# An expert list of 48 places, three per expert, weight loads in pieces through three buffers, and two transposes moved to TensorE

**Trace summary.** How to read it: one execution, slowest core, us unless ns; L and a number is a source line. 1 busy time by engine, 2 the same in 40 slices (tenths; PEclk the granted TensorE clock), 3 DMA queues, 4 the chain that set the end, 5 groups by cost and what they waited for, 6 DMA issues and landing times.

```text
span 1621.5 us, 46257 instructions; the slowest of 8 cores (1566.8 to 1621.5 us)
## 1 busy us (share of the span) xinstructions
PE 1151.3 (71%) x19474; PEld 860.5 (53%) x19474; DVE 810.8 (50%) x2011; ACT 502.7 (31%) x1205; POOL 295.8 (18%) x312
## 2 busy tenths in 40 slices
PE   0289797778778898646249869989758966955930
PEld 0066565556556666434237647868546755743710
DVE  1066575556566677444435525555524633631538
ACT  0045353344434454322023313333312311311310
POOL 1010011001111111110322313322312311310125
PEclk9989898889889999867579989999978978986975
DMA  9712612111111111491393999997998998899189
GB/s 169 156 22 45 128 46 45 31 35 48 42 42 35 32 38 36 88 144 52 59 177 62 167 172 161 174 222 136 196 210 148 183 179 163 147 172 190 47 292 341
DMA packets 73992, 195.96 MB, mean 121 GB/s; under 512 B 44912, under 2 KB 45424, under 8 KB 66752
## 3 DMA queue, kind: packets, MB, share of 16 engines
q0 software_dynamic: 29344, 136.23, 48.0%
q1 hardware_dynamic: 44448, 56.77, 11.6%
HBM read 671.29 MB, written 33.44 MB: 435 GB/s over the span
## 4 chain that ended last, share of the span: by engine, by line
PE 45%; DMA 20%; DVE 13%; issue 9%; another core or an unknown queue 6%; ACT 5%; SPq 2%; POOL 1%; ACTq 0%; DVEq 0%; POOLq 0%
PE pb L845 8%; DMA sa_gu<-wgu,wpi_i 8%; PE pb L847 8%; PE pb L866 8%; PE pb L666 6%; PE pb L674 3%; DMA sc_gu<-wgu,wpi_i 3%; DMA sc_dn<-wd,wdi_i 3%; DMA sb_gu<-wgu,wpi_i 2%; DMA wv_sb<-wv 2%; PE pb L578 2%; DVE tt L930 2%; SPq L364 2%; PE pb L556 2%
## 5 line engine op out<-in xcount | busy, mean ns | idle before, releaser
L1262 DVE TENSOR_SCALAR g<-pb,bias_f 128x128 bf16<-128x128 f32 x376 | 105.5, 343 | 297.6 <-PE pb L845 297.6
L1434 ACT ACTIVATE u<-pb,bias_f 128x128 bf16<-128x128 f32 x376 | 107.5, 369 | 406.2 <-PE pb L847 406.2
L845 PE MATMUL pb<-hxT,sa_gu 128*128 128x128 bf16 x1024 | 136.5, 235 | 74.5 <-DMA sa_gu<-wgu,wpi_i 73.1
L930 DVE TENSOR_TENSOR tt<-pb,tt 128x512 bf16<-128x512 f32 x160 | 109.5, 685 | 99.0 <-PE pb L578 86.8
L845 PEld LDWEIGHTS pb<-hxT,sa_gu 128*128 128x128 bf16 x1024 | 109.3, 107 | 80.3 <-issue 79.0
L845 PE MATMUL pb<-hxT,sc_gu 128*128 128x128 bf16 x1024 | 126.0, 226 | 30.6 <-DMA sc_gu<-wgu,wpi_i 30.2
L459 POOL TENSOR_TENSOR tt<-mt,idrep 128x512 bf16<-128x512 bf16 x32 | 36.8, 1151 | 585.4 <-DVE mt L984 585.4
L1330 ACT ACTIVATE mm<-pb 128x512 bf16<-128x512 f32 x160 | 95.1, 594 | 150.3 <-PE pb L556 132.8
L847 PE MATMUL pb<-hxT,sa_gu 128*128 128x128 bf16 x1024 | 136.5, 235 | 2.9 <-issue 2.9
L845 PE MATMUL pb<-hxT,sb_gu 128*128 128x128 bf16 x960 | 114.6, 223 | 17.5 <-DMA sb_gu<-wgu,wpi_i 17.5
L847 PE MATMUL pb<-hxT,sc_gu 128*128 128x128 bf16 x1024 | 126.0, 226 | 0.0
(11 more groups left out here) (212 smaller groups left out, 2380.6 us busy)
## 6 DMA issues: line engine op xcount, KB each, us to landing
oed<-outst SPq DMA_DIRECT2D x47, 256.0 KB
x<-x SPq DMA_DIRECT2D x16, 512.0 KB, 5.6
xsp<-x SPq DMA_DIRECT2D x16, 512.0 KB, 15.0
sc_gu<-wgu POOLq DMA_DIRECT2D x2, 2048.0 KB
hs<-h2b SPq DMA_DIRECT2D x16, 256.0 KB, 2.6
sa_gu<-wgu POOLq DMA_DIRECT2D x2, 2048.0 KB
sa_gu<-xsp SPq DMA_DIRECT2D x8, 512.0 KB, 7.2
out<-sa_gu SPq DMA_DIRECT2D x8, 512.0 KB
```

Source lines behind the costliest of these rows:

```text
L845: mg = pe.matmul(psum[2 * g][:, f * EW:(f + 1) * EW], gu_w[st_][:, w0:w0 + 128], rhs, start=first, stop=last)
L930: ve.tensor_tensor(out=acc, in0=psum[BC][:, :], in1=acc, op=ALU.add)._wait_ge(s_Tm, lvl(t, k, sub) + 1).then_inc(s_Te, 1)
L1262: ve.tensor_scalar(out=g1[g][:, f * EW:(f + 1) * EW], in0=psum[2 * g][:, f * EW:(f + 1) * EW], scalar1=bias_f[n % 2][:, 4 * g + f:4 * g + ...
L1434: ac.activation(out=u1[g][:, f * EW:(f + 1) * EW], in_=psum[2 * g + 1][:, f * EW:(f + 1) * EW], func=AF.Identity, bias=bias_f[n % 2][:, 8 ...
```

**Starting point.**

| | before |
|---|---|
| time, median of 3 runs | 1615.83 us (1612.58 to 1623.47) |
| profiled execution: its time, span of its slowest core (core 5) | 1623.01 us, 1621.5 us |
| spans of the 8 cores | 1596.8, 1591.1, 1566.8, 1590.9, 1604.4, 1621.5, 1606.0, 1614.2 us |
| core 5: PE, VectorE, ScalarE busy | 71%, 50%, 31% of the span |
| core 5: software DMA queue | 136.23 MB, 48.0% of 16 engines' span |
| core 0, core 2: software DMA queue | 142.52 MB, 136.23 MB |
| core 5: first gate matmul, last down matmul of the experts | 803.4 us, 1554.0 us |
| core 5: median from issue to landing, wk, wv, wq | 17.4, 31.0, 44.0 us |
| core 5: PE's waits for gathered weights, 800 to 1540 us | 152 us in 24 waits of up to 19.3 us |

**Task.**

```python
# x: (8, 2048, 1024); 16 heads of 64; 16 experts, two per token
x = x + delta_net(layernorm(x))      # chunked delta rule, four 1024x1024 projections
t = layernorm(x)
logits = t @ Wg.T + bg
top_vals, top_idx = top_k(logits, 2)
rw = softmax(top_vals)
# for each of a token's two experts e:
gu = t @ Wgu[e] + bgu[e]             # 1024 -> 2048
gate, up = min(gu[::2], 7), clip(gu[1::2], -7, 7)
y_e = ((up + 1) * gate * sigmoid(1.702 * gate)) @ Wd[e] + bd[e]
x = x + sum(rw[e] * y_e)
```

**Change tried.** The list has 48 places, three for each expert (`PER`), and is walked from 0 to 47; an expert with two tiles has an empty third place. If any expert needs more than three tiles (`most`), the dense layout comes back through the index. The three buffers hold one expert each in rotation, by `tile // 3 % 3`. Expert 1 is loaded during the attention half in place of expert 15. Expert 2 and those behind it are loaded in three pieces, one per step, the first once the gate and up matmuls have left the buffer; the gathers that check places two and three of an expert stay. Tiles 0 and 1 of the attention half are transposed by TensorE through PSUM, with one copy by ScalarE and one by VectorE, and the loads of x wait for wk and wv in SyncE's queue before the third tile's DMA transpose. The diff is cut; what is left out renames buffers or recounts semaphores.

```diff
@@ -19,10 +19,10 @@
 NT = T // 128
 NC8 = 8
 NXS = 8
-XG = ((0, 1), (1, 2), (2, 4), (4, 8))
 EW = 128
-LA, LB, LC = 16, 15, 16
-NTL = LA + LB + LC
+PER = 3
+NBUF = 3
+NTL = PER * E
 NH2 = 2
 NHB = 8
 BIG = 1.0e6
@@ -30,16 +30,14 @@
 
 def walk():
 
-    order = [(0, 0, 0), (1, 0, NTL - 1)]
-    for k in range(LB):
-        order += [(0, k + 1, k + 1), (1, k + 1, NTL - 2 - k), (2, k, LA + k)]
-    following = [None] * NTL
-    for n, (st, _, _) in enumerate(order):
-        for m in range(n + 1, NTL):
-            if following[n] is None and order[m][0] == st:
-                following[n] = m
-    return order, following
-
+    steps = sorted((PER * e + k, e, k) for e in range(E) for k in range(PER))
+    order = [PER * e + k for _, e, k in steps]
+    step_of = {tile: n for n, tile in enumerate(order)}
+    piece_at = {n: (PER * (NBUF - 1), n) for n in range(PER)}
+    for e in range(E - NBUF):
+        for w in range(PER):
+            piece_at[step_of[PER * e + PER - 1] + 1 + w] = (PER * (e + NBUF), w)
+    return order, step_of, piece_at
 
 
 def build():
...
 
         def loads_before(n):
 
-            st_, r, _ = order[n]
-            return r + (1 if st_ == 2 else 2)
+            group, k = order[n] // PER, order[n] % PER
+            return group // NBUF * PER + k + (1 if group % NBUF == NBUF - 1 else 2)
+
+        def buf(tile):
+
+            return tile // PER % NBUF
...
-            for n, (lo, hi) in enumerate(XG):
-                if n >= 2:
-                    sp.wait_ge((d_wk, d_wv)[n - 2], 16)
+            def first_x(lo, hi):
                 for t in range(lo, hi):
                     sp.dma_start(out=xs(t), in_=xr[:, t, :]).then_inc(d_x[t], 16)
+            first_x(0, 2)
             sp.wait_ge(s_cst, 4)
-            sp.dma_start(out=tab_d.rearrange("(p k) c -> p (k c)", p=128), in_=u_sb).then_inc(d_pre, 16)
+            sp.dma_start(out=tab_d.rearrange("(p k) c -> p (k c)", p=128), in_=u_sb).then_inc(d_tab, 16)
 
             def turn(t):
                 sp.wait_ge(s_lnv, 5 * t + 5)
-                if t >= 2:
-                    sp.wait_ge(s_q, 2 * (t - 1))
+                sp.wait_ge(s_q, 2 * (t - 1))
...
                 sp.dma_start(out=xsp_d[t * 128:(t + 1) * 128, :], in_=xs(t)).then_inc(d_sp[t % NXS], 16)
-            turn(0)
-            turn(1)
+            sp.wait_ge(d_wk, 16)
+            first_x(2, 4)
+            sp.wait_ge(d_wv, 16)
+            first_x(4, NXS)
             for i in range(0, NT + 2):
...
                 if i == 1:
-                    load_gu(1, E - 1)
+                    load_gu(1, 1)
                 if i >= 3:
...
-            gp.wait_ge(s_wix, 6)
-            for st_ in range(2):
+            gp.wait_ge(s_wix, 5)
+
+            def check_first(st_):
                 for done in (d_g0, d_g1, d_dn):
                     gp.wait_ge(done[st_], 16)
-            for n in (0, 1, 4):
                 for h in range(2):
-                    gather_gu(n, h)
-                gather_dn(n)
+                    gather_gu(PER * st_, h)
+                gather_dn(PER * st_)
+            check_first(0)
+            check_first(1)
             for n in range(4, NHB):
                 gather_h(n)
             for n in range(NTL):
+                if n in piece_at:
+                    tile, w = piece_at[n]
+                    last = step_of[tile - PER * NBUF + PER - 1] if tile >= PER * NBUF else None
+                    if last is not None:
+                        if w < 2:
+                            gp.wait_ge(s_up, 2 * last + w + 1)
+                        else:
+                            gp.wait_ge(s_dn, last + 1)
+                    if w < 2:
+                        gather_gu(tile, w)
+                    else:
+                        gather_dn(tile)
                 if n >= 1 and n - 1 + NHB < NTL:
                     gp.wait_ge(s_xp, n)
                     gather_h(n - 1 + NHB)
-                if following[n] is not None:
+                if order[n] % PER < PER - 1:
                     for h in range(2):
                         gp.wait_ge(s_up, 2 * n + h + 1)
-                        gather_gu(following[n], h)
-                if n >= 1 and following[n - 1] is not None:
+                        gather_gu(order[n] + 1, h)
+                if n >= 1 and order[n - 1] % PER < PER - 1:
                     gp.wait_ge(s_dn, n)
-                    gather_dn(following[n - 1])
+                    gather_dn(order[n - 1] + 1)
...
+            def h_transpose(t):
+                if t == 1:
+                    pe.wait_ge(s_qe, 1)
+                transpose8(BP0, hst[t], s_lnv, 5 * t + 5, s_hT)
...
                     if f < NT:
-                        if s == 1:
+                        if s == 0 and f < 2:
+                            h_transpose(f)
+                        elif s == 1:
                             if f == 0:
                                 pe.wait_ge(d_wk, 16)
-                            pe.wait_ge(d_hT[f % 2], 32 * (f // 2 + 1))
+                            if f < 2:
+                                pe.wait_ge(s_hTk, 2 * f + 2)
+                            else:
+                                pe.wait_ge(d_hT[f % 2], 32 * (f // 2))
                             pe.wait_ge(s_Gm, 4 * f)
...
-                if t >= 2:
-                    ve.wait_ge(d_hT[t % 2], 32 * (t // 2))
+                if 2 <= t < 4:
+                    ve.wait_ge(s_hT, t - 1)
+                elif t >= 4:
+                    ve.wait_ge(d_hT[t % 2], 32 * (t // 2 - 1))
...
+            def h_keep(t):
+                ve.tensor_copy(hft[t][:, :, 128:192], hft[t][:, :, 0:64]
+                               )._wait_ge(s_hTk, 2 * t + 1).then_inc(s_hTk, 1)
...
+            def h_keep(t):
+                ac.activation(out=hft[t][:, :, 0:128],
+                              in_=psbf[BP0][:, 0:D].rearrange("p (c w) -> p c w", w=128), func=AF.Copy
+                              )._wait_ge(s_hT, t + 1).then_inc(s_hTk, 1)
...
-            nt, tend, tbase = [cnt3[:, E * w:E * (w + 1)] for w in range(3)]
+            nt, cb, tbase = [cnt3[:, E * w:E * (w + 1)] for w in range(3)]
...
+            ve.tensor_reduce(out=most[:, 0:1], in_=nt, axis=AX.X, op=ALU.max).then_inc(s_ix, 1)
+            ve.tensor_reduce(out=cb, in_=grid(E), axis=AX.X, op=ALU.add)._wait_ge(s_ix, 3).then_inc(s_ix, 1)
+            ve.tensor_scalar(out=most[:, 1:2], in0=most[:, 0:1], scalar1=float(PER), scalar2=None, op0=ALU.is_le
+                             )._wait_ge(s_ix, 4).then_inc(s_ix, 1)
+            ve.tensor_tensor(out=tbase, in0=iota_3, in1=cb, op=ALU.subtract)._wait_ge(s_ix, 5).then_inc(s_ix, 1)
+            ve.wait_ge(s_ix, 7)
+            ve.scalar_tensor_tensor(out=tbase, in0=tbase, scalar=most[:, 1:2], in1=cb, op0=ALU.mult, op1=ALU.add
+                                    ).then_inc(s_ix, 1)
+            ve.wait_ge(s_ix, 8)
+            ve.tensor_tensor(out=grid(NTL), in0=tbase.unsqueeze(1).to_broadcast([128, NTL, E]),
                              in1=iota_n.unsqueeze(2).to_broadcast([128, NTL, E]), op=ALU.is_le).then_inc(s_ix, 1)
-            ve.tensor_reduce(out=widx, in_=grid(NTL), axis=AX.X, op=ALU.add)._wait_ge(s_ix, 6).then_inc(s_ix, 1)
-            ve.tensor_scalar(out=et, in0=widx, scalar1=float(E - 1), scalar2=None, op0=ALU.min
-                             )._wait_ge(s_ix, 7).then_inc(s_ix, 1)
-            ve.tensor_tensor(out=one3, in0=et.unsqueeze(2).to_broadcast([128, NTL, E]),
-                             in1=iotaE2[:, 0:E].unsqueeze(1).to_broadcast([128, NTL, E]), op=ALU.is_equal
-                             )._wait_ge(s_ix, IX_EXP).then_inc(s_ix, 1)
...
+            et3 = et.rearrange("p (g k) -> p g k", k=PER)
+            epv3 = epv.rearrange("p (g k) -> p g k", k=PER)
+            ve.tensor_copy(epv3[:, :, 1:PER], et3[:, :, 0:PER - 1]).then_inc(s_wix, 1)
+            ve.tensor_copy(epv3[:, NBUF:E, 0], et3[:, 0:E - NBUF, PER - 1]).then_inc(s_wix, 1)
             ve.tensor_scalar(out=ohe, in0=et, scalar1=iota_p[:, 0:1], scalar2=None, op0=ALU.is_equal
                              ).then_inc(s_ohe, 1)
-
-            ve.tensor_copy(epv[:, 1:LA], et[:, 0:LA - 1]).then_inc(s_wix, 1)
-            ve.tensor_copy(epv[:, LA + 1:LA + LB], et[:, LA:LA + LB - 1]).then_inc(s_wix, 1)
-            ve.tensor_copy(epv[:, LA + LB:NTL - 1], et[:, LA + LB + 1:NTL]).then_inc(s_wix, 1)
```

More of the change, by code:

```diff
@@ L100, in build @@
         iota_m = place("iota_m", E, F32)
+        iota_3 = place("iota_3", E, F32)
+        step_e = place("step_e", E, F32)
+        most = place("most", 2, F32)
         iota_n = place("iota_n", NTL, F32)
@@ L180, in stream @@
             return place(name + "_gu", 2 * NC8 * D, BF16), place(name + "_dn", NC8 * D, BF16)
-        gu_w, dn_w = zip(stream("sa", off_w), stream("sc", off_c), stream("sb", off_o))
+        gu_w, dn_w = zip(stream("sa", off_w), stream("sb", off_c), stream("sc", off_o))
         top[0] = off_m
@@ L206, in build @@
         end_e = top[0]
```

(87 more changed lines are left out.)

**Predicted.** The prediction took PE's start to wait on transposes in SyncE's queue and the expert stage to be bound by the DMA. Start 28 and stage 27 us saved, index work 1 us added: 1616 - 28 - 27 + 1 = 1562 us, range 1530 to 1598.

**Outcome.** The edit saved 2.7% of the run time.

| | before | change |
|---|---|---|
| time, median | 1615.84 us (10 runs) | 1575.1 us (1556.87 to 1609.49, 10 runs) |
| ratio to before | | 0.9725, 95% interval 0.9684 to 0.9766 |
| profiled execution: span of its slowest core | 1621.5 us (core 5) | 1557.1 us (core 6) |
| software DMA queue, on every core | 129.94 to 142.52 MB | 130.21 MB |
| mean of 8 cores: first gate matmul at | 767.9 us | 734.7 us |

The change is faster by 2.75%, some 44 us. The three means are worked out from the trace of one execution each. They add up to 66 us, more than the ratio gives, because the profiled execution of before is one of its longer ones (its cores' mean span is 1599.0 us) and that of the change its shortest by that measure (1533.3).

A forecast was written before the change was run, and what follows sets the result against it.

The forecast's parts named there:

- a stage term: Expert stage, 803 to 1554 us: 27 us saved, taken between 16 with stalls and 67 without.
- The first two transposes: Start: they sit in SyncE's queue for 27.48 us; with TensorE transposing, Q's projection starts near 50 us, 28 us saved.
- PE waits at two steps of three: Expert stage: empty gathers of an expert's second and third tile stand behind the piece just issued; step put at 15.8 us.
- the 16 of that sum: Expert stage: 42 steps of 15.8 us, 664, plus six without loads, 71, make 735 us instead of 751.
- a stage without stalls: Expert stage without PE's waits at empty gathers and the low clock behind them: 684 us, 67 saved.
- One load less: Expert stage: 16 loads of an expert instead of 17, 35 us of DMA less.
- The strongest way to the other side: Expert stage: every step waits through empty gathers, PE at low clock, near 18 us a step; 1664 us; slower given 0.04.

**Why the prediction held, and which of its terms did not.**

The forecast was 1562 us with a range of 1530 to 1598, 54 less than before; the change took 1575.1, a ratio of 0.9725 (0.9684 to 0.9766), some 44 less. **The main cause is the start**: with nothing but TensorE's transposes of the first two tiles in place of DMAs, the kernel before took 0.9869 of its time, 21 us less (13 to 30). The new expert list with its pieces, alone, gave 0.993, 11 us (4 to 18), and its trace puts them at the end, behind the last down matmul (60.8 us instead of 73.3). The stage of the expert matmuls gave next to nothing, although the change drops one or two loads of 6.3 MB on most cores, because PE waits at the second place of each expert for gathers that move no weights (the empty gathers) and drops behind the loads; with these left out the stage took 671.6 us. The time fell inside the range with some luck: a stage term that did not come was in part made up by a gain at the end that was not forecast.

1. *The first two transposes wait 27 us in SyncE's queue behind the weights; with TensorE doing them Q can be projected near 50 us, 28 us are saved and kept.* Right. Q's projection of the first tile went from 81.8 to 49.6 us, when wq landed, and the first gate matmul of the experts from 767.9 to 734.7 us in the mean of the cores (763.4 in another trace with the old start). With this part alone the mean span fell by 25 us.

2. *The empty gathers stand behind the piece just issued, so PE waits at two steps of three, and a step takes 15.8 us.* The queueing and the size are right, the count of the waits is not. In the trace a gather into the buffer of expert 0, which moves no weights, takes 12.89 us right after the first piece of expert 2 was issued; an expert takes 46.6 us, 15.5 per step. But PE waits long only at one step of three, the second place: 13 waits of 6.5 to 10.8 us on the slowest core. Two runs show what the gathers cost. Without them, with every piece issued at the same point of PE's walk, the kernel took 1485.75 us, 0.9215 of before. With the three pieces issued together, so that the same gathers stand behind three pieces, it took 1834.32 us, 71 us per expert on the slowest core, with the same bytes. Yet without the gathers an expert still took 45.5 us once PE had caught up with the loads, so the bytes hold the step to nearly what was measured; what the gathers do is to keep PE behind the loads. When the last weights had landed, PE had 77 us of steps left on the slowest core, and 32 without the gathers. How much of the kernel before's own 152 us of waits for gathered weights were of this kind was not tried. The Trainium skill says ("DMA: Bandwidth & Descriptors", section "Queues, rings and completion order") of the queues of SyncE and ScalarE that a semaphore's increment is a strongly ordered write that lands only after every earlier write from that DMA engine, across its queues. The traces agree, for gathers on GpSimd's queue: 13 us behind one piece of 2.1 MB, 29 us behind three.

3. *42 steps with loads and six without make 735 us instead of 751; I take 27 us saved instead of the 16 of that sum.* This is the term that failed. In two traces of the change the stage took 738.8 and 742.0 us, in the one of before 757.8, so 16 to 19 us by the traces, and never 27. But both traces of the change are of short executions, and start and end hardly vary between traces. With them taken off the mean span of all compared executions, the stage is 752 us in the change, 751 with the old start and the new list, and 749 to 753 in the kernel before: not even the 16 are there on average. The 27 came from leaning towards a stage without stalls, priced at 684 us; that stage exists, at 671.6, but only once the empty gathers are gone.

4. *One load less is 35 us of DMA.* True as an amount and wrong as a saving. In the kernel before, a core with 16 loads (129.94 MB) took 746 us for the stage, those with 17 took 747 to 770, those with 18 took 756 to 774: about 10 us a load at most. In the change the loads were all there 77 us before the last down matmul on the slowest core, so the last load is not what ends the stage. Without the empty gathers it was 32 us.

5. *Nothing was said of the end.* There the change saved 13 us in the traces, from 73.3 us behind the last down matmul to 59.8. On one core that was followed in both traces the store of the last rows took 14.85 us in the chain before and 2.11 after. It stands behind the 8.4 MB of loads of x, which now have 32 us instead of 14 ahead of the last down matmul. This reading was tested once, by issuing those loads a step later, and the time did not rise (0.9717 of before, 60.8 us); there they still had 23 us. So the cause is argued, not isolated, and which buffers the loads go to, which changed as well, was not tried by itself. The 13 us missed at the end hid about half of the 27 that the stage did not give.

6. *The strongest way to the other side was that every step waits and PE stays at its low clock, 1664 us.* It did not come: on the slowest core the granted clock was 0.90 to 0.92 through the stage, between its two levels and near the upper, as PE works 38 us of every 47. With the pieces together and PE at work 38 us of 71 the clock was 0.74.

**What to carry to other kernels.**

A DMA that moves nothing is not free where PE waits for its semaphore: here it took as long as the pieces ahead of it in its queue. Before a load is cut into pieces or moved, list for each wait of the busiest engine what has been issued ahead of it on the same queue; here some 82 us lay in empty gathers (0.9215 of the time before against 0.9725), nearly twice what the change gained. When a prediction has one price with a stall and one without, take the price of the case that the order of issue gives, and don't mix them. A load less saves time only where the last load is what ends the stage. And size a stage by more than one trace: two traces made this one 16 to 19 us shorter, and the mean of the timed executions leaves nothing of it.

**What was not expected of the hardware.**

With the empty indirect gathers the DMA share was 0.89 and the rate 169 GB/s, without them 0.99 and 176 GB/s: the share fell by a tenth and the rate by only 4%. The gathers are empty of weights but not of packets: GpSimd's queue has 29856 packets with them and 16032 without, 144 for each of the 96, for 0.06 MB in all. Two thirds of what they cost by the traces, 45 of 67 us, was that PE still had 77 us of steps when the last weights had landed and not 32; for 42 of the 77 the DMA share was 0.07. The other surprise is the single DMA transpose whose issue took 27.5 us on SyncE's queue, against 1.2 us for the median of the sixteen.
